# A four-layer convolution and attention network: two of the last three attentions alternate on six PSUM banks, one semaphore is split, and the table of places is written anew

### What is the reference?

```python
cross = lambda t: cross_attention(t, cr_wq, cr_bq, cr_wk, cr_bk, cr_wv, cr_bv, gamma)
ctx_channel = cross(spatial_weighted(x, w_q_right, w_v_right, w_up, b_up))
ctx_spatial = cross(channel_weighted(x, w_q_left, w_v_left))
return cross(ctx_spatial + ctx_channel)
```

### What does the change do?

1. **The last pair.** A second list, `LAST_PARTS`, sets the order of the tail: attention 0's parts up to maximum, then attention 1's, and from exp on the two attentions part by part in turn (exp.0 exp.1 sum.0 sum.1 ... mix.0 mix.1). Attention 2 follows as before, but with energy and maximum counted among its early parts. A second ring, `att_last`, deals the results of the last pair out over six banks, `att_t` and `work_t`; it takes over from the first ring by `after`. The matmuls on zeros go to `ysum` behind the part pool, and their numbers are new.
2. **Buffers.** `es`, `st`, `lse4`, `t3`, `rest`, `gap` and `ow` stand there twice and are taken by x % 2. share is computed in place, in `gap`, and no longer in `ares[2]`. `pt` is indexed by (d + x) % 2. The semaphores of values, p and out are three each, one per attention. The waits that guarded the single buffers are gone; a wait of DVE's key_rows for the energy of the attention before it is new, and mix.2 waits for the store of the pair before, as share did. DVE clears two more small buffers at the start.
3. **The start.** The weights of the offset convolution have a semaphore of their own; the wait for the rest of `FIRST` stands behind the first offset convolution.
4. **Places.** The whole table is new, for pairs 0 to 2 as they stand in the convolutions of pairs 1 to 3.

```diff
+LATE_BOTH = """exp sum log lse turn split p0 p_exp0 p1 p_exp1 gap gap_cut share out0 out_copy0
+               p2 p_exp2 p3 p_exp3 out1 out_copy1 mix""".split()
+LAST_PARTS = FIRST_PARTS + [(name, x) for x in range(2) for name in EARLY]
+LAST_PARTS += [(name, x) for name in LATE_BOTH for x in range(2)]
+LAST_PARTS += [(name, 2) for name in EARLY + LATE]
...
     def may_fill(self, i, item):
+        if self.before[item] is None and self.after is not None:
+            slot = self.place[item][0]
+            return self.after.read[self.after.last[slot]][0](i, 0) if slot < len(self.after.tiles) else None
...
-            0z7=pixel 0spread=ctx 0first=scale 0tap1b=values0.0 0tap1c=query.0 0tap1d=keys.0 0tap2c=values1.0
+            0spread=pixel,ctx 0first=scale 0tap0b=values0.0 0tap0c=query.0,keys.0 0tap0x=values1.0 0tap1b=energy.0
...
-LAST = """conv1_0.0=4 conv2_0.0=6 pool.0=12 theta.0=2 pixel.0=3 scale.0=4 values0.0=5 query.0=1 turn.0=11 p0.0=4 gap.0=2
-         p2.0=2 p3.0=3 out0.0=2 values0.1=1 keys.1=4 turn.1=11 p0.1=4 gap.1=2 p2.1=2 p3.1=3 out0.1=2 values0.2=16
-         turn.2=11 p0.2=4 gap.2=2 p2.2=2 p3.2=3 out0.2=2"""
+LAST = """conv1_0.0=5 conv2_0.0=15 pool.0=16 theta.0=2 pixel.0=5 scale.0=6 values0.0=7 query.0=9 turn.0=12 p0.0=5 p0.1=1
+         p2.1=7 out1.0=2 values0.2=32 turn.2=14 p0.2=6 out1.2=8"""
...
+        att_last = Ring(nc, ctx, "last", att_t + [tile[:, b, :] for tile in work_t for b in range(2)], last_items, fills,
+                        first=PAIRS - 1, after=att_all)
+        def att(i):
+            return att_last if i == PAIRS - 1 else att_all
...
-            for part in PARTS:
+            for part in LAST_PARTS:
                 attend(PAIRS - 1, *part)
...
                     act.wait_ge(*d_ready(i, 2 * x + 2))
-                    if x:
-                        act.wait_ge(*m_mul(i, x))
-                    else:
-                        act.wait_ge(*stored(i, 0))
-                    nc.scalar.activation(share[:], gap[:], ACT.Exp, scale=-1.0).then_inc(g_step.sem, 1)
+                    share = gap[x % 2]
+                    nc.scalar.activation(share[:], share[:], ACT.Exp, scale=-1.0).then_inc(g_step.sem, 1)
...
-            w((first_loaded, 16 * n_first))
...
                     elif i == 0:
+                        w((woff_loaded, 16))
                         offset_conv(i, l, x_padded(i, 2))
                     if l == 0:
+                        w((first_loaded, 16 * n_first))
                         w((loaded, 16 * n_const))
```

More of the change, by code:

```diff
@@ L150, in full_sem, with part_of_item @@
         return self.full[self.place[item][0]].sem
+def part_of_item(item):
+    name, rest = item[0], item[1:]
+    if name in ("pool_logits", "pixel_logits", "avg", "theta", "ctx", "scale"):
+        return {"pool_logits": "pool", "pixel_logits": "pixel", "avg": "average"}.get(name, name), 0
+    x = rest[0]
+    if name == "v":
+        return f"values{rest[1]}", x
+    if name == "p":
+        return f"p{rest[1] // 2}", x
+    if name == "o":
+        return f"out{rest[1]}", x
+    return {"q": "query", "k": "keys", "e": "energy", "lse": "turn", "d": "gap"}[name], x
 WIDE_BATCHES = 2 * (9 + 9 + TAPS * NT)
-EARLY = """columns values0 values_copy0 query query_copy keys keys_copy key_rows values1 values_copy1""".split()
-LATE = """energy maximum exp sum log lse turn split p0 p_exp0 gap gap_cut p1 p_exp1 share p2 p_exp2 p3 p_exp3
+EARLY = """columns values0 values_copy0 query query_copy keys keys_copy key_rows values1 values_copy1 energy maximum""".split()
+LATE = """exp sum log lse turn split p0 p_exp0 gap gap_cut p1 p_exp1 share p2 p_exp2 p3 p_exp3
           out0 out_copy0 out1 out_copy1 mix""".split()
+LATE_BOTH = """exp sum log lse turn split p0 p_exp0 p1 p_exp1 gap gap_cut share out0 out_copy0
+               p2 p_exp2 p3 p_exp3 out1 out_copy1 mix""".split()
 PARTS = [(name,) for name in """sum_layers gate_logits lgt lgd gate_map hmax_a hmax dil_a dil conv1_0 conv1_1 conv1_2 hidden0 hidden1
@@ L192 @@
-    "DVE": """0start=sum_layers,lgt,lgd,gate_map,hmax_a 0mask1=hmax,dil_a,dil,hidden0 0m0a=hidden1 0reach=second0
-            0z4=second1,gated,third,mean 0m2b=average_copy,pool_max,theta_spread 0z7=pooled 0z8=pixel_max 0tap0a=ctx_copy
-            0tap0b=pixel_norm 0tap1c=channel,spatial 0tap2b=query_copy.0 0tap3b=key_rows.0 0tap3c=maximum.0 0tap4b=sum.0
-            0tap4c=lse.0 0tap5b=split.0 0tap6c=gap_cut.0 0tap8c=mix.0,query_copy.1 1moved1=key_rows.1 1raw=maximum.1
-            1start=sum.1,lse.1,split.1 1m0b=gap_cut.1 1z7=mix.1 1tap0c=query_copy.2 1tap1b=key_rows.2,maximum.2
-            1tap2c=sum.2 1tap3c=lse.2 1tap4b=split.2 1tap5c=gap_cut.2 end=mix.2""",
@@ new lines @@
+    "DVE": """0start=sum_layers,lgt,lgd 0mask0=gate_map 0mask1=hmax_a,hmax,dil_a,dil 0m0b=hidden0 0m1a=hidden1
+            0z4=second0,second1,gated,third 0m2a=mean 0z6=average_copy 0z7=pool_max,theta_spread,pooled
+            0z8=pixel_max,ctx_copy 0tap0b=pixel_norm,channel 0tap1b=spatial,query_copy.0 0tap1c=key_rows.0
+            0tap2b=maximum.0 0tap3b=sum.0 0tap4c=lse.0 0tap5a=split.0 0tap6b=gap_cut.0 0tap8b=mix.0
+            0tap8c=query_copy.1,key_rows.1,maximum.1,sum.1,lse.1 1raw=split.1 1start=gap_cut.1 1z4=mix.1 1z6=query_copy.2
+            1z7=key_rows.2 1tap0c=maximum.2 1tap2b=sum.2 1tap2c=lse.2 1tap3a=split.2 1tap4b=gap_cut.2 1tap8c=mix.2""",
@@ L207, in places @@
+    "POOL": """0y2=columns.0,key_rows.0,columns.1,key_rows.1 1y1=columns.2 end=key_rows.2""",
+}
+LAST = """conv1_0.0=5 conv2_0.0=15 pool.0=16 theta.0=2 pixel.0=5 scale.0=6 values0.0=7 query.0=9 turn.0=12 p0.0=5 p0.1=1
+         p2.1=7 out1.0=2 values0.2=32 turn.2=14 p0.2=6 out1.2=8"""
 def places(engine):
```

274 lines of the change are left out of this document (143 added, 131 removed).

### What did one profiled run look like?

The page is one execution under the profiler, slowest core; times in us unless marked ns, Lnnn a source line. Parts: engine busy times, 40 slices in busy tenths (PEclk is TensorE's granted clock), DMA queues, the critical chain, the costliest instruction groups (busy, mean ns, idle before and its releaser), DMA issues. The chain is left out here.

```text
span 714.8 us, 18942 instructions
## 1 busy us (share of the span) xinstructions
PE 582.3 (81%) x8239; PEld 376.0 (53%) x8239; DVE 423.4 (59%) x816; ACT 354.0 (50%) x595; POOL 134.6 (19%) x93
## 2 busy tenths in 40 slices
PE   3568779867998699788997699778988698879885
PEld 1225435534775477345774477336755475446553
DVE  4256446697846665786747564896665665542252
ACT  1364464546466645655548544764548443134423
POOL 1040041032111410142112410142013210020110
PEclk9879969999998889989998799999997898999999
DMA  6300100000010000000010000000000000000000
GB/s 197 85 0 3 35 0 3 2 1 2 2 36 1 1 2 3 18 2 1 3 35 1 1 3 19 1 1 2 3 1 2 1 3 18 1 1 2 1 1 20
DMA packets 6900, 9.21 MB, mean 13 GB/s; under 512 B 3072, under 2 KB 4448, under 8 KB 6816
## 3 DMA queue, kind: packets, MB, share of 16 engines
q1 hardware_dynamic: 6816, 7.97, 3.7%
HBM read 6.79 MB, written 1.18 MB: 11 GB/s over the span
## 5 line engine op out<-in xcount | busy, mean ns | idle before, releaser
L869 DVE TENSOR_TENSOR prod<-work_ps,hx 128x300 f32<-128x300 f32 (+6 forms) x216 | 98.8, 497 | 76.3 <-PE work_ps L1267 33.3
L1284 PE MATMUL ysum<-prod,zt 64*64 64x100 f32 (+21 forms) x3456 | 88.3, 241 | 1.1 <-DVE prod L869 1.1
L719 ACT COPY hx<-work_ps 128x864 f32<-128x864 f32 (+1 forms) x72 | 58.8, 817 | 56.0 <-PE work_ps L1251 52.9
L1284 PEld LDWEIGHTS ysum<-prod,zt 64*64 64x64 f32 x3456 | 73.7, 137 | 18.6 <-issue 14.7
L624 POOL TENSOR_TENSOR haty<-hatf_y,haty 96x768 f16<-96x768 f32 (+1 forms) x24 | 40.4, 1685 | 218.1 <-ACT hatf_y L697 218.1
L1386 PE MATMUL work_ps<-wdcn_sb,xd 64*64 64x288 f32 x576 | 56.1, 474 | 2.7 <-DVE zt L565 1.4
L1267 PE MATMUL work_ps<-haty,sely_sb 128*128 128x240 f16 (+4 forms) x216 | 47.4, 282 | 7.7 <-issue 4.9
L809 ACT ACTIVATE pt<-att_ps 96x288 f32<-96x288 f32 x96 | 33.5, 399 | 40.3 <-PE att_ps L1489 40.3
L624 POOL TENSOR_TENSOR hatx<-hatf_x,hatx 96x864 f16<-96x864 f32 (+1 forms) x24 | 40.4, 1685 | 58.6 <-DVE hatx L998 58.6
L749 ACT COPY vs<-att_ps 96x384 f32<-96x384 f32 x48 | 22.4, 474 | 43.3 <-PE att_ps L1472 43.1
L565 DVE COPY zt<-work_ps 128x576 f32<-128x576 f32 x40 | 29.6, 751 | 20.4 <-PE work_ps L1386 20.2
(11 more groups left out here) (172 smaller groups left out, 1128.3 us busy)
## 6 DMA issues: line engine op xcount, KB each, us to landing
xd<-x SPq DMA_DIRECT2D x16, 144.0 KB, 2.9
...
```

The source lines that it names most:

```text
L719: nc.scalar.copy(hx[k % 3][:, 0:n].rearrange("p (x h n) -> p h x n", x=NT, h=2), work.tile(item)[:, :, 0:n // 2].rearrange("p h (x n) -> p ...
L869: return v.tensor_tensor(out_view, at(work.tile(("hy", l, k))[:, bank, :], first + column(l, kx, 0)[0], [(SIDE, NT), (W, r1 - r0), (1, n)] ...
L1284: last = mm(at(ysum[j * C:(j + 1) * C, s, :], (a0 - j * HR) * W + ca, [(W, a1 - a0), (1, cb - ca)]), zt[own, NT * cy + cx, k * C:(k + 1) * C],
```

### What were the times without the change?

| what | us |
|---|---|
| median of 3 runs (lowest, highest) | 720.31 (716.18, 721.42) |
| the profiled execution: its own time | 716.67 |
| its span, first to last instruction | 714.8 |
| pair 0's two layers, up to its norm | 132 |
| each of pairs 1 to 3, from norm to norm | about 155 |
| the tail, from the last norm to the end | 115 |

### What was predicted before the run?

PE bounds the taps, a chain through ACT and DVE the preparation, with a hole between; a chain of waits bounds the tail. Tail -11.4, places -17.0, start 0: -28.4, 692 us against a median of 720.3; range 674 to 714.

### Faster or slower?

New time over old: 0.9757, so faster.

The changed kernel takes 702.32 us (median of 4 runs, 700.56 to 703.88), the kernel before, run beside it on the same chip, 719.08 (716.18 to 721.42): a ratio of 0.9757, 95% interval 0.9726 to 0.9789. That is 16.8 us, where the prediction had 28. Ratios here compare undisturbed runs alone, so they may differ a little from the quotient of two medians. The profiled execution took 701.74.

The account below looks back on a forecast made before the run.

Parts of the forecast that it names:

- the preparation was bound elsewhere: Pairs 1 to 3: ACT's chain ends the preparation, the wait returns in z and y steps; only tail's -11.4, 709; chance 0.18.
- Tail, attentions 0 and 1: Last pair: the first two attentions alternate part by part, so attention 2's input stands at 674.0 instead of 684.6: -10.6 us.
- Lock step (rival 2): Tail: attention 0 loses what attention 1 wins; only -2.0 of the tail remains, with the places' -17.0: 701; chance 0.12.
- the slower case (rival 4): Layer 0's taps: PE waits at query.0 for POOL's columns, 5.0 us, 8.2 a pair in all: 733; chance 0.07.
- Tail, attention 2: Last attention: with six banks p1 to p3 no longer wait for p_exp to empty a bank: -2.0 us (0 to -2.6).
- More fillers ahead: Tail: nine more fillers at conv2_0 and two at pixel, 2.3 us if nothing hides them, half taken: +1.2 us.
- New places: Pairs 1 to 3: attention parts moved to new places in preparation and taps: -17.0 us, between -30.2 and +9.7.
- The wait goes: -14.2. The halved clock after it: -4.0: End of layer 1's preparation: values0.2's wait for mix.1 vanishes, -14.2 us, and its half-clock run after it, -4.0 us.
- Query.2, keys.2 and values1.2 move out of the taps: -12.0: Layer 1: some 4 us a pair move from PE's full taps into the preparation: -12.0, or 0 if that grows as much.
- What comes later instead: Pairs 1 to 3: waits of 0.6 at values0.2, 1.9 at query.0, 1.9 ahead of layer 0's norm, three times: +13.2 us.
- The shared port: mix.1 on DVE beside POOL's hats: the DVE/GpSimd port lock would cost 1.1 us a pair, 3.4 in all; left out.
- The signs for "right": No values0 wait for mix.1 above 1.5 us; tail values0.0 to values0.2 46 us, p0.2 to mix 10; z0 at 27.

Follow-up runs that it names:

- the two ACT experiments: Changed kernel with, on ACT, p_exp1.1, share.1 and p_exp2.1 behind y0's third hat instruction (702.67 us), or share.1 alone behind x0's second hat instruction (703.68 us).
- The kernel without the first wait: Kernel before, with attention 2 reading x3 instead of mix.1's sum, so values0.2 no longer waits for mix.1: 725.87 us, ratio 1.0081.
- the one with both waits removed: Kernel before, with attention 2 reading x3 and mix.1 on DVE behind the copy of z8 instead of ahead of it: 714.62 us, ratio 0.9935.

### Why was the prediction right and wrong?

The direction and the range held (faster, 702.3 within 674 to 714); the size was 11 us too large. Of the rivals, the first, "the preparation was bound elsewhere", named the outcome, though by ACT's chain, which the two ACT experiments speak against, and at 709, since it had the tail too small. That 702.3 lies even in the forecast's own range, 681 to 703, is luck: the places gave some 2 us instead of 17, and the tail happened to give 3 to 4 more than its 11.4.

*Tail, attentions 0 and 1* (-10.6): right in mechanism, too small. It is 13.2 (56.6 less 43.4). p0.0 came 19.8 after values0.0 where I stepped 20.6, and out1.1 ended 36.6 after it instead of 39.5: PE's late parts of the two attentions took 14.5 together where I put two times 8.5 (a p part 1.08 instead of 1.25). The 1.5 and 0.4 that I put at ACT's share are there, as fillers of 1.5 (658.47 to 659.99) and 0.5 (663.19 to 663.72). Lock step (rival 2) is ruled out, and so is the slower case (rival 4): query.0 waits at most 1.0 where it needed 5.0.

*Tail, attention 2* (-2.0): 2.5 from p0.2 to the mix, and 0.6 on the way to p0.2. *More fillers ahead* (+1.2): +1.8 (32.55 less 30.73 from the last normalization to values0.0); taking them out gave 1.6 back. Together -14.5 instead of -11.4.

*New places* (-17.0): measured -0.6 in the profiles and some -2 by the runs. By its steps:
- "The wait goes: -14.2. The halved clock after it: -4.0", with 0.6 a pair given back: **this is the step that failed.** Layer 1's preparation should have lost 16.4; it grew by 2.4. I read the wait at its place in PE's order and wrote that the last hat was ready at 405.77, so that nothing else held tap 0. Something did: DVE's copy of z8, queued behind mix.1, ended 0.6 after values0.2 had begun, and PE waits for it ahead of tap 0. The kernel without the first wait shows it (no gain, 6.39 of waiting one step on), the one with both waits removed confirms it (36 to 29.9). In the changed table mix.1 was moved as a whole, ahead of m2's mask step and of z6 to z8, and attention 2's parts came in among those; the stage stayed 36 to 37 long, at a clock of 0.76 to 0.86, and values0.2 still ran at half clock. What holds the end of that stage is PE itself: from values0.2 on it is busy to tap 0 (30.4 of 31.8 us in the three pairs). Its wait for mix.1 makes 1.6 a pair, and taking keys.2 and values1.2 out again and putting values0.2 behind z7 made 1.8. What holds the 26 us up to values0.2, beyond this wait, is not settled; the two other orders of ACT did not shorten the stage.
- "Query.2, keys.2 and values1.2 move out of the taps: -12.0": right, -10.9. The alternative that I gave, "or 0 if the preparation grows as much", was the true one: the preparation kept its length, since they filled on PE the room that the wait left.
- "What comes later instead", in layer 0: 11.4 forecast (1.9 at query.0, 1.9 ahead of the norm, three times), 5.7 measured, in the taps. The 2.2 by which layer 0's preparations are longer are not of the places: the kernel with the old places and the new tail is 2.4 longer there. query.0 waits up to 1.0 for POOL's columns, and values0.0, which took 1.55 before, takes 2.71 in pair 2.
- The first stage's offset weights: 0, and 0 it is; PE's first instruction of step z0 stands at 26.74 where it stood at 27.03.

*The shared port.* I left out of the sum that mix.1 would meet POOL's hats again. It does, in each of the three pairs: L1225 took 1.91 in pair 1 and 0.76 in the others, L1231 1.99 in pairs 2 and 3 and 0.82 in pair 1, each time while POOL subtracted y1's hat (400.07 in the rows above). That is 1.15 a pair, as the row of before had it. By the rule of the Trainium skill (SBUF — State Buffer, section Who interferes with whom) the sum would have been 3.4 smaller, and the trace agrees with the rule: L1231 began 0.09 behind POOL's subtraction in pair 2 and ended 0.63 behind its end.

Of the signs that I gave for "wrong" one came true, pairs 1 to 3 still 155 us long (464.5 in sum), and the last in part: layer 0's taps grew by 5.7 of the 8.5 that layer 1 saves. The signs for "right" in the tail held (43.4 and 9.8). The first one (no wait above 1.5) held in two pairs of three (3.0, 1.1 and 1.1) and proved nothing, since a wait can end without the stage becoming shorter.
